# One routing space in four rounds instead of two halves, in a decoder block with a routed feed-forward

### Which function is being tuned?

```python
x = x + attn(layernorm(x))        # 1024-entry bank: gelu(scores / norm * sqrt(n)) @ v
x = x + xattn(layernorm(x), ctx)  # softmax cross-attention to 77 context rows
x = x + ffn(layernorm(x))
...
def ffn(x):                       # E = 8 experts, top 2, I = 448, H = 128
    h = rms_weight * (x * rsqrt(mean(x * x) + 1e-6))
    scores = softmax(h @ gate_w.T)
    top_w, top_i = top_k(scores, 2)
    top_w = top_w / sum(top_w)
    cw = einsum('tke,tk->te', one_hot(top_i), top_w)
    a, g = h @ w1[e].T, h @ w3[e].T              # every expert e
    eo = (silu(a) * g) @ w2[e].T
    return x + einsum('eth,te->th', eo, cw)
```

### What was edited?

Both halves share one space of rows: each expert has a fixed region of 33 blocks of 128 rows, and the rounds append to it. The choice of experts comes in four rounds of two groups; those of rounds 0 and 1 are at the end of iterations 3 and 5, those of rounds 2 and 3 are beside the expert tiles. The walk has 2 x 32 + 7 = 71 tiles in three stages of 25, 16 and 30; which expert and which block a tile takes is worked out on VectorE before each stage, and SP reads the block's number into a register for each load. The loads go through a ring of 11 buffers. Each row carries its target and its routing weight (a tanh of the logits' difference instead of an exponential and a reciprocal), and the weight is applied with the gate. The fills of the row tensor are gone; null blocks and one padding block for each expert are written during the tiles. Six groups are combined on GpSimd beside the tiles and two on VectorE at the end. Loops over tiles are unrolled.

```diff
-CONSTS = 14
+CONSTS = 12
 XB = 3
 CB = 2
-HALVES = 2
+ROUNDS = 4
+HB = 4
+RING = 11
...
-    HT = NT // HALVES
-    HG = NG // HALVES
-    FT = (2 * HT * P + E * (P - 1)) // P
-    assert S == P and D == P and E == NG and NI * IC == I and FT % FU == 0 and FT // FU >= 3
-    R = D + 1
-    YT = 2 * HT * P
-    hrows = [nc.dram_tensor(f"hrows{h}", (FT * P, R), F32, kind="Internal").ap() for h in range(HALVES)]
-    yrows = [nc.dram_tensor(f"yrows{h}", (YT + FU * P, D), F32, kind="Internal").ap() for h in range(HALVES)]
+    RT = NT // ROUNDS
+    RG = NG // ROUNDS
+    BLOCKS = (NT * P) // P + 1
+    ROUTED_GROUPS = (4, 6, 8)
+    LEAST = [2 * g * GT - (E - 1) for g in ROUTED_GROUPS[:2]]
+    MOST = 2 * NT + E - 1
+    COUNTS = (LEAST[0], LEAST[1] - LEAST[0], MOST - LEAST[1])
+    STARTS = (0, LEAST[0], LEAST[1])
+    TILES = MOST
+    EARLY = 2 * ROUTED_GROUPS[1] * GT + E - 1
+    NULLS = E - 1
+    assert S == P and D == P and E == NG and NI * IC == I and GT * RG == RT
+    R = D + 2
+    YT = 2 * NT * P
+    hrows = nc.dram_tensor("hrows", ((E * BLOCKS + NULLS) * P, R), F32, kind="Internal").ap()
+    yrows = nc.dram_tensor("yrows", (YT + (E + NULLS) * P, D), F32, kind="Internal").ap()
...
-            def fill(h, u):
-                sp.wait_ge(s["consts"], CONSTS)
-                rows = hrows[h].rearrange("(m u p) r -> u p m r", u=FU, p=P)
-                sp.dma_start(rows[u], spread(pad[:, u, :], 1, FT // FU)).then_inc(s["zfill"], 16)
...
+            def load(n):
+                u = n % RING
+                if n >= RING:
+                    m = n - RING
+                    sp.wait_ge(y_free[m % FU], 16 * (m // FU + 1))
+                reg = row_reg[n % 4]
+                sp.reg_load(reg, tile_at[0:1, n:n + 1])
+                sp.dma_start(hrow[:, u, :], blocks[bass.ds(sp.snap(reg, min_val=0, max_val=E * BLOCKS + NULLS - 1), 1), :, :]
+                             .rearrange("o p r -> p (o r)")).then_inc(hrow_in[u], 16)
+            def write_nulls():
+                sp.wait_ge(s["nulls_made"], 2)
+                sp.dma_start(blocks[E * BLOCKS:E * BLOCKS + NULLS].rearrange("b p r -> p b r"), pads[:, 0:NULLS, :]).then_inc(s["nulls_in"], 16)
+            def write_pads():
+                sp.wait_ge(s["stage_ready"], 3)
+                sp.wait_ge(s["pads_made"], 1)
+                for e in range(E):
+                    reg = row_reg[e % 4]
+                    sp.reg_load(reg, pad_at[0:1, e:e + 1])
+                    sp.dma_start(hrows[bass.ds(sp.snap(reg, min_val=0, max_val=E * BLOCKS * P - P), P), :], pads[:, e, :]).then_inc(s["pads_in"], 16)
+            def results(g):
+                sp.dma_start(got(g), yrows[0:YT, :].rearrange("(p t k) d -> p t k d", t=NT, k=2)[:, g * GT:(g + 1) * GT, :, :]).then_inc(y_in[g], 16)
...
+            sp.wait_ge(s["x1T_ready"], NG)
+            sp.wait_ge(s["stage_ready"], 1)
+            for r in range(2):
+                sp.wait_ge(sent[r], 16 * 2 * RT)
+            for n in range(TILES):
+                if n == STARTS[1]:
+                    sp.wait_ge(s["stage_ready"], 2)
+                    sp.wait_ge(sent[2], 16 * 2 * RT)
+                if n == STARTS[2]:
+                    sp.wait_ge(sent[3], 16 * 2 * RT)
+                    sp.wait_ge(s["nulls_in"], 16)
+                    sp.wait_ge(s["pads_in"], 16 * E)
+                load(n)
+                if n == NULLS_AT:
+                    write_nulls()
+                if n == PADS_AT:
+                    write_pads()
+                if n == EARLY + RING:
+                    tiles_stored(EARLY)
+                if EARLY + RING <= n < EARLY + RING + HB:
+                    results(n - EARLY - RING)
+            for g in range(HB, ROUTED_GROUPS[1]):
+                sp.wait_ge(combined[g - HB], 1)
+                results(g)
+            for g in range(ROUTED_GROUPS[1] - HB):
+                store(g)
+            for g in range(ROUTED_GROUPS[1] - HB, ROUTED_GROUPS[1]):
+                store(g)
+            tiles_stored(TILES)
+            for g in range(ROUTED_GROUPS[1], NG):
...
             def attn_scores(g):
-                if g == ROUTE - 1:
-                    pe.wait_ge(s["counts_copied"], 1)
+                wait(pe, s["counts_copied"], {3: 1, 5: 2}.get(g, 0))
...
-            def route(h):
-                pe.wait_ge(s["negsc_ready"], ROUTE - 1 if h == 0 else NG)
-                pe.wait_ge(s["chosen_ready"], h + 1)
+            def route(r):
+                pe.wait_ge(s["negsc_ready"], (3, 5, NG, NG)[r])
+                pe.wait_ge(s["lg_copied"], (2, 4, prev + 1, NG)[r])
+                pe.wait_ge(s["chosen_ready"], r + 1)
...
+                    if c == 2 and i in ROUTE:
+                        route(ROUTE[i])
...
+            def shares(r):
+                act.wait_ge(s["gap_ready"], r + 1)
+                tl = slice(r * RT, (r + 1) * RT)
+                nc.scalar.activation(share[:, tl], gap[:, tl], ACT.Tanh, scale=0.5).then_inc(s["share_ready"], 1)
...
+                if g >= HB:
+                    dve.wait_ge(sent[(g - HB) // RG], 16 * 2 * RT)
+                for j in range(GT):
+                    t = V.tensor_scalar(kept[:, g % HB, j, :, 0:D], spread(xa[:, g * GT + j, :], 1, 2), mv3[:, j, 0:1], both3[:, j:j + 1],
                                         ALU.subtract, ALU.mult)
...
+            def rows_of(r):
+                for k in range(2):
+                    link(V.tensor_tensor(mine[:], hot[k][:], place[:], ALU.mult))
+                    link(V.tensor_reduce(posf[:], mine[:], AX.X, ALU.add))
+                    link(V.tensor_copy(pos[k][:, r * RT:(r + 1) * RT], posf[:]))
+                dve.sem_inc(s["pos_ready"], 1)
+            def mix_weights(r):
+                dve.wait_ge(s["share_ready"], r + 1)
+                b = r * RG % HB
+                for k in range(2):
+                    t = V.tensor_scalar(kept[:, b:b + RG, :, k, D + 1], share[:, r * RT:(r + 1) * RT].rearrange("p (g t) -> p g t", g=RG),
+                                        (0.5, -0.5)[k], 0.5, ALU.mult, ALU.add)
+                t.then_inc(s["weights_ready"], 1)
...
+            def stage_owner(q):
+                K, marks = COUNTS[q], 2 * E if q == 2 else E - 1
+                link(V.tensor_tensor(past[:, 0:K, 0:marks], spread(starts[:, 1:marks + 1], 1, K), spread(tile_no[:, 0:K], 2, marks), ALU.is_le))
+                link(V.tensor_reduce(owner[:, 0:K], past[:, 0:K, 0:marks], AX.X, ALU.add))
+                at = slice(STARTS[q], STARTS[q] + K)
+                if q == 2:
+                    link(V.tensor_scalar(wrap[:, 0:K], owner[:, 0:K], float(E), float(-E), ALU.is_ge, ALU.mult))
+                    link(V.tensor_tensor(owner[:, 0:K], owner[:, 0:K], wrap[:, 0:K], ALU.add))
+                    link(V.tensor_scalar(expert[:, at], owner[:, 0:K], float(E - 1), None, ALU.min))
+                else:
+                    link(V.tensor_copy(expert[:, at], owner[:, 0:K]))
+            def stage_rows(q):
+                K, marks = COUNTS[q], 2 * E if q == 2 else E - 1
+                link(V.tensor_tensor(past[:, 0:K, 0:marks], past[:, 0:K, 0:marks], spread(step_to[:, 0:marks], 1, K), ALU.mult))
+                link(V.tensor_reduce(moved[:, 0:K], past[:, 0:K, 0:marks], AX.X, ALU.add))
+                link(V.scalar_tensor_tensor(out=moved[:, 0:K], in0=moved[:, 0:K], scalar=base[:, 0:1], in1=tile_no[:, 0:K], op0=ALU.add, op1=ALU.add))
+                link(V.tensor_copy(tile_at[:, STARTS[q]:STARTS[q] + K], moved[:, 0:K]))
+                dve.sem_inc(s["stage_ready"], 1)
...
+                    if step is copy_logits and i + 1 in ROUTE:
+                        choose_first(ROUTE[i + 1])
+                    if step is sums and i + 1 in ROUTE:
+                        choose_second(ROUTE[i + 1])
+                    if step is norm2 and i in ROUTE:
+                        copy_counts(ROUTE[i])
+                        next_rows(ROUTE[i])
+                        rows_of(ROUTE[i])
+                    if step is shift and i in ROUTE:
+                        mix_weights(ROUTE[i])
+                if i == 6:
+                    stage_parts(0)
+                    stage_owner(0)
+                    stage_rows(0)
+                    stage_taken(0)
...
+                V.scalar_tensor_tensor(out=act_s[:, n % FU, :], in0=silu[:], scalar=hrow[:, n % RING, D + 1:D + 2], in1=sbank[1][:, 0:I],
+                                       op0=ALU.mult, op1=ALU.mult).then_inc(s["act_ready"], 1)
...
             places = {2: [(copy_logits, prev)],
                       3: [(add_attn, last)],
-                      8: [(norm3, last)],
-                      9: [(rows3, last)],
-                      10: [(copy_logits, last), (choose_first, 1)],
-                      11: [(choose_second, 1)],
-                      13: [(copy_counts, 1), (next_rows, 1)],
-                      15: [(first_rows, 1)],
-                      17: [(second_rows, 1)],
-                      20: [(mix_weights, 0)]}
```

(186 more changed lines are left out.)

344 lines of the change are left out of this document (157 added, 187 removed).

### Where does the old version spend its time?

The page is one execution under the profiler, slowest core; times in us unless marked ns, Lnnn a source line. Parts: engine busy times, 40 slices in busy tenths (PEclk is TensorE's granted clock), DMA queues, the critical chain, the costliest instruction groups (busy, mean ns, idle before and its releaser), DMA issues.

```text
span 467.3 us, 8968 instructions
## 1 busy us (share of the span) xinstructions
PE 392.4 (84%) x2322; PEld 320.1 (68%) x2323; DVE 267.7 (57%) x863; ACT 234.1 (50%) x513; POOL 219.7 (47%) x222
## 2 busy tenths in 40 slices
PE   4499899999998959733969999999999999999800
PEld 3465566777675636432858899888899999999700
DVE  0312136363446542323488887766787878788645
ACT  1355667867765554423442455544555555555400
POOL 1033435424241086871032777677643478873431
PEclk9689989999998999885787999999999999999955
DMA  8710717852522011111010222222213341113152
GB/s 253 218 30 31 170 59 170 179 153 66 112 54 35 12 48 46 39 46 35 13 30 29 81 75 81 66 77 76 70 50 95 96 145 46 56 49 116 51 191 90
DMA packets 44025, 38.99 MB, mean 83 GB/s; under 512 B 5248, under 2 KB 37888, under 8 KB 44000
## 3 DMA queue, kind: packets, MB, share of 16 engines
q1 hardware_dynamic: 39456, 29.34, 24.1%
q0 software_dynamic: 4544, 9.35, 5.5%
HBM read 22.08 MB, written 16.59 MB: 83 GB/s over the span
## 4 chain that ended last, share of the span: by engine, by line
PE 49%; POOL 21%; issue 8%; DVE 8%; DMA 8%; ACT 2%; SPq 1%; DVEq 0%; POOLq 0%; ACTq 0%
PE s L381 19%; POOL hrows L1181 13%; PE o_acc L398 7%; POOL yrows L1221 5%; PE gb L588 5%; DMA xT_s<-xT 4%; PE gb L590 2%; DVE xa L1082 2%; PE ab L585 2%; PE tb L585 2%; DMA hrows<-hk,pos 1%; PE vb L585 1%; PE gb L407 1%; POOL scales L1120 1%; PE o_acc L561 1%
## 5 line engine op out<-in xcount | busy, mean ns | idle before, releaser
L1221 POOL DMA_INDIRECT yrows<-ysb,target x78 | 75.5, 968 | 87.8 <-DVE ysb L1041 78.9
L588 PE MATMUL gb<-w,turned_hi 112*128 x312 | 99.7, 366 | 1.4 <-DVE ysb L1041 1.4
L1181 POOL DMA_INDIRECT hrows<-hk,pos x64 | 61.9, 968 | 32.6 <-issue 31.7
L381 PE MATMUL s<-w_hi,hT_hi 128*128 x156 | 69.8, 447 | 1.2 <-DVE hT_lo L1029 1.2
L398 PE MATMUL o_acc<-shared,vN_s 128*128 128x512 f32 x128 | 69.9, 639 | 0.1
L590 PE MATMUL gb<-w,turned_lo 112*128 x312 | 69.9, 224 | 0.0
L639 ACT ACTIVATE shared<-s 128x512 f32<-128x512 f32 x64 | 37.8, 597 | 58.9 <-PE s L381 58.8
L588 PEld LDWEIGHTS gb<-w,turned_hi 112*128 112x128 f32 x312 | 62.6, 201 | 6.6 <-issue 1.9
L590 PEld LDWEIGHTS gb<-w,turned_lo 112*128 112x128 f32 x312 | 60.6, 194 | 0.0
L381 PE MATMUL s<-w_hi,hT_lo 128*128 x156 | 58.4, 375 | 0.0
L381 PE MATMUL s<-w_lo,hT_hi 128*128 x156 | 58.1, 373 | 0.0
(11 more groups left out here) (177 smaller groups left out, 822.9 us busy)
## 6 DMA issues: line engine op xcount, KB each, us to landing
hrows<-silu SPq DMA_DIRECT2D x6, 838.5 KB, 7.8
hrow<-hrows SPq DMA_DIRECT2D x78, 64.5 KB
hk<-yrows SPq DMA_DIRECT2D x8, 512.0 KB, 4.1
w_raw<-w13T SPq DMA_DIRECT2D x8, 448.0 KB, 3.7
xT_s<-xT SPq DMA_DIRECT2D x8, 256.0 KB, 6.7
out<-xa SPq DMA_DIRECT2D x8, 256.0 KB, 2.4
w_raw<-w2T SPq DMA_DIRECT2D x8, 224.0 KB, 4.3
yrows<-ysb,target POOLq DMA_INDIRECT x78, 2.2
```

The source lines that it names most:

```text
L381: mm = nc.tensor.matmul(dst, left[a], right[b], start=(k == 0), stop=(k == 2))
L588: nc.tensor.matmul(gbank[:, 0:2 * P], aT_hi[:, u, c, :], w2_2[:, bass.ds(at_c, 2 * P)], start=(c == 0), stop=False)
L1181: G.indirect_dma_start(hrows[h], bass.IndirectOffsetOnAxis(pos[k][:, t:t + 1], 0), hk_rows[:, t, :], None).then_inc(scattered[h][k], 16)
L1221: G.indirect_dma_start(yrows[m // FT], bass.IndirectOffsetOnAxis(target[:, m:m + 1], 0), ysb[:, m % FU, :], None).then_inc(y_free[m % FU], 16)
```

### How fast was the old version?

| | |
|---|---|
| time, median of 3 (lowest to highest) | 467.34 us (466.36 to 469.07) |
| the profiled execution: its time, its span | 469.15 us, 467.3 us |
| mean granted TensorE clock | 0.919 |
| TensorE matmuls busy | 392.4 us (84%) |
| VectorE busy | 267.7 us (57%) |
| ScalarE busy | 234.1 us (50%) |
| GpSimd busy | 219.7 us (47%) |

### What did the forecast say?

The prediction took the attention stage to be bound by TensorE, but its end by GpSimd's scatters, followed by 78 expert tiles and a serial tail. Terms: 467 - 19 - 9 - 7 - 3 + 5 = 434 us, range 420 to 448.

### What happened to the run time?

The kernel now needs 6.4% less time.

| | before | after |
|---|---|---|
| time, median (lowest to highest), 4 runs each on one chip | 466.85 us (465.73 to 469.07) | 437.30 us (436.08 to 438.66) |
| ratio, 95% interval | | 0.9362 (0.9317 to 0.9407) |
| profiled execution: time, span | 469.15, 467.3 us | 436.08, 434.4 us |
| first result scatter of a tile | 234.3 us | 221.0 us |
| last result scatter | 445.2 us | 422.9 us |

The change makes the kernel 29.6 us faster, 6.3%. The last three rows of the table cut them exactly: 13.3 us in the head (all that comes ahead of the first result scatter), 9.0 us in the walk over the tiles (210.9 to 201.9 us), 10.6 us in the tail.

What follows compares the result with a forecast made beforehand.

Steps and rivals of the forecast that it cites:

- Seven tiles fewer are 19 us.: Walk over expert tiles: one routing space for all tokens gives 71 tiles instead of 78, 7 x 2.74 = 19 us less.
- Routing and waits at tiles 25 and 41 cost 5 us.: Added costs: twice the row copies, small dependent VectorE operations, register loads, waits for scatters at both tiles; 5 us more.
- Half of the scatters early are worth 9 us, the fills 3 us.: Attention stage's end: 16 of 32 scatters in iterations 4 and 5 take back 9 of 18 us; no block fills, 3 less.
- The term for the fills: Attention stage: the block fills of 0.8 MB each are gone, 3 us less.
- Two groups instead of more, weight already applied: 7 us of the tail.: Tail after the last tile: VectorE's adds cover two groups, with the weight already applied; about 7 us less.
- The other side: Rounds 2 and 3 stretch each tile by 0.7 us to 3.45, 50 us more: 475 us; given little, slower 0.03.

### Why was the prediction right, and which of its terms were off?

The prediction was 434 us with a range of 420 to 448 and faster as all but certain; measured were 437.3 us, from 466.85. Its reasons held in kind. Two of its terms had the wrong size, what the change costs (5 us said, 8.7 in the walk alone) and what the tail gives (7 us said, 10.6 measured), and these errors mostly cancel, which is luck. The sum took 33 us off the time; the medians are 29.6 us apart. The two traces are 32.9 us apart, but this match is chance as well, as the trace of before was of an execution slower than its median.

**The main cause.** The gain has three parts of like size, cut in the traces at the first and the last result scatter. The head is 13.3 us shorter, mainly since half of the first 32 scatters of rows leave in iterations 4 and 5 and TensorE no longer stands still before the expert stage: the last of the 32 leaves at 190.1 us instead of 209.3, TensorE's wait of 10.7 us for the first expert block is gone, and it worked 19.04 of the 20 us from 205 to 225 us, against 7.05 before. With these scatters moved back to iterations 6 and 7 the first result came 7.1 us later and the kernel took 443.2 us. The tail is 10.6 us shorter, 7.8 of it VectorE's adds. The walk over the tiles is 9.0 us shorter, and that is what is left of seven tiles less.

**"Seven tiles fewer are 19 us."** The steady tile costs 2.57 us before and 2.58 after, so the tiles were worth 18 us. The walk got only 9.0 us shorter, for its first 30 intervals took 100.1 us instead of 91.4. The price per tile was right; that the walk would hand all of it over was not. The kernel before with six tiles fewer (and its fills shorter by the same blocks) shows the same: 15.4 us of tiles less, a walk 8.4 us shorter, and 456.4 us for the kernel.

**"Routing and waits at tiles 25 and 41 cost 5 us."** This is the step that failed. The place was named and the wait at tile 25 was found, but it took 6.5 us by itself: TensorE waited 4.3 us for the first block of the second stage, and then worked for 3 us at a granted clock of 0.50, so that the interval was 9.1 us instead of 2.58. Another 3.5 us went in the six intervals just before (15 to 20), which averaged 3.16 us while VectorE made the tables of the third stage; that the tables are the cause is read from the trace, and no run moved them. (Together they are 10.0 us; the other early intervals were a little shorter than before.) At tile 41 there was no wait. GpSimd's queue makes the wait. In tiles 17 to 21 it has one scatter of results and two of rows, one of token round 2 and one of round 3, 3.8 us of work at 1.27 us each in a tile of 2.58 us. With round 3 begun at tile 23 the interval at tile 25 fell to 3.7 us, and a wait of 2.1 us came at tile 41, where there had been none; begun at tile 20 the two were 6.5 us and none. The kernel took 435.8 and 434.2 us. A row of the profile before could have told: GpSimd's scatters were already back to back there, 1.26 us apart without a further gap from 297 to 332 us, and the kernel with six tiles fewer, in which the second half's first block was wanted sooner, waited 4.1 us for the last of them.

**"Half of the scatters early are worth 9 us, the fills 3 us."** 12 us for a head that got 13.3 us shorter. The scatters' part measured 7.1 us in the trace and 5.9 us in the time. The term for the fills is not borne out: with six fills of 0.8 MB put back TensorE had no wait for the loads of `xT`, and the median was 1.2 us longer, but in another set of runs; by the ratio to the kernel before it was not longer at all. In one trace the first result came 4.4 us later, at a lower granted clock. A part of the 13.3 us is no gain of the change: with six tiles fewer the kernel before had its first result at 230.7 instead of 234.3 us, with a granted clock of 1.00 instead of 0.93 from 50 to 75 us, where the changed kernel has 1.00 too. Against that execution the head is 9.7 us shorter, of which 7.1 are the scatters. What the rest is stays open; moving the scatters back did not bring back the whole order of before, since the last of the 32 then left at 201.4 us and not at 209.3.

The small VectorE operations, which the prediction had in its 5 us, cost in the head too: at 165 us VectorE works for 4.5 us on the first stage's tables ahead of the add on which TensorE waits.

```profile
165.33 0.25 DVE count_i L984
165.61 0.18 DVE full_i L985
...
166.83 0.35 DVE past L1011
167.21 0.35 DVE owner L1012
...
169.80 0.70 DVE stream L844
```

The first lines are table work, the last is the add. That this order costs the 4.5 us of TensorE's wait is read from the trace; moving the tables was not tried.

**"Two groups instead of more, weight already applied: 7 us of the tail."** VectorE's adds fell from 10.5 to 2.7 us, 7.8 us, and most of the rest of the tail's 10.6 us is the time from the last add to the end, 5.2 us before and 2.8 after. But the number of groups is the small part: with four groups behind the walk instead of two the tail grew by 2.8 us, to 14.3, and was still 7.8 us shorter than before. What the adds had paid for was their form: 24 scaled adds of 128x128 for three groups, where the changed kernel adds 128x512 without a weight in 0.69 us; and GpSimd's combining of the fourth group beside them. Eight of the 24 took 5.92 us while GpSimd worked, from 453.1 to 458.0 us, and the next eight, after it had ended, took 2.20 us. An estimate from these numbers: 3.7 us of the 7.8 are the work beside GpSimd, 2.6 us the form of the add (2.20 us for a group instead of 1.35, three times), 1.35 us the third group. No run separates the first two.

The Trainium skill (SBUF — State Buffer, "Who interferes with whom") says that a VectorE instruction with two inputs in SBUF contends with a GpSimd instruction that reads SBUF. This trace agrees: both read two operands from SBUF there, and the median of the 24 adds is 0.347 us, the longest 1.419 us.

**The other side.** A walk in which each tile is 0.7 us longer was given little chance. The average interval did become longer, by 0.145 us, nearly all of it in the first 30. The time given for this case does not follow from its own figures: 50 us on top of 434 are 484 us, not 475. What grew were a few intervals, not each tile.

### What carries over to other kernels?

Price work that is taken from a pipelined loop at the loop's steady interval, and then look for the other queue that has a deadline inside it: here GpSimd's scatters at 1.27 us each must be out before the next stage's first block, and a shorter walk brings that deadline nearer. Count an engine's instructions up to each deadline, not its busy share: GpSimd's was 48% over the kernel, while from 262 to 288 us, up to the first deadline, it had no gap of more than 0.31 us. When two jobs with deadlines share such a queue, start the later one only when the earlier is out, and see that its own deadline still holds.

### What did the runs show of the hardware?

- In these traces a short wait of TensorE costs more than its length. A wait of 4.3 us made an interval 6.5 us longer, one of 2.2 us 3.9 us longer and one of 2.1 us (round 3 from tile 23) 4.1 us longer. In the stretches around the first, with length, busy us of each engine, clock, DMA share and GB/s, TensorE does 0.73 us of work in 5 us, and the granted clock is 0.50 right behind them, the lower of its two levels (1.2 GHz):

```profile
288.00:293.00 5.00, 0.73 (x4) 0.28 (x2) 0.97 (x2) 0.26 (x1) 3.86 (x4) 0.75 0.25 75
293.00:296.00 3.00, 2.94 (x12) 2.47 (x12) 1.03 (x2) 0.80 (x2) 1.94 (x2) 0.50 0.50 122
296.00:300.00 4.00, 4.00 (x27) 3.76 (x26) 2.28 (x5) 1.80 (x4) 1.93 (x2) 0.84 0.24 67
```

- The kernel before took 466.85, 467.08 and 471.85 us in three sets of runs, the last two on different chips, while VectorE's first sum of a tile's result began at 220.3 us both in the changed kernel's trace of the first set and, with round 3 from tile 20, in that of the third.
- A result scatter beside the reading back of 0.5 MB blocks took up to 7.9 us to land (with round 3 from tile 20, median 2.5 us; in the changed kernel the longest took 5.9 us, median 2.3 us).
